# Four score groups in a run, and weight splits at other places, in the attention layers of a float32 block

## The diff under test

It alters only the order of work and of waits. On TensorE the score groups run four at once, then two value projections, then four groups with the first two transposes between and behind them, then the last value projection; value products then run ahead of the transpose two groups on. VectorE and ScalarE follow: the splits of units 9 and 10 move, unit 9 on VectorE and unit 10 on ScalarE to behind the softmax. The hidden layer takes outputs 4 and 5 by feature before the turned ones. The first split of a layer on ScalarE moves behind the high halves of both rows. The norm multiplies by its gain while the root is taken. Unit 20's high half goes ahead of the last root.

```diff
-def ln_scale(dve, m, step, src, t, n):
+def ln_scale(dve, m, step, src, t, n, meanwhile=None):
...
+    if meanwhile is not None:
+        step.done(meanwhile())
     dve.wait_ge(m.ln_rooted, (n - 1) * B + t + 1)
...
+FF2_UNIT_AT = (1, 3, 6, 7)
+FF1_ORDER = (4, 5, 0, 1, 2, 3, 6, 7)
+def hidden_place(f):
+    return FF1_ORDER.index(f) + 1
...
             act.activation(m.ff_t[:, u, :], m.bank[KR_BANKS[u]][:], ACT.Copy).then_inc(m.kr_tok_done, 1)
-            if u == 0:
-                unit(RING)
...
+        unit(RING)
         unit(RING + 1)
...
         exps(0)
         exps(1)
+        exps(2)
         values(0)
-        for g in range(2, 6):
-            exps(g)
+        exps(3)
+        unit(9)
+        exps(4)
+        exps(5)
+        transposed(1)
+        exps(6)
         values(1)
-        exps(6)
-        transposed(1)
         exps(7)
...
         vector_hi(3)
+        unit(10)
...
-            if f % 2:
-                unit(14 + f // 2)
+            if p in FF2_UNIT_AT:
+                unit(U_FF2 + FF2_UNIT_AT.index(p))
         unit(18)
         ln_root(act, m, i * 2 + 4, 0)
         unit(19)
+        unit(20)
         ln_root(act, m, i * 2 + 4, 1)
-        unit(20)
...
         values(0)
-        for g in range(0, SG, 2):
-            if g == 4:
-                values(1)
+        for g in range(4):
             maxima(g)
-            if g == 6:
-                transposed(0)
-            maxima(g + 1)
-            if g == 6:
-                transposed(2)
-            normed(g)
-            normed(g + 1)
-            if g == 0:
-                unit(8)
-            if g == 4:
-                unit(9)
+        normed(0)
+        normed(1)
+        unit(8)
+        normed(2)
+        values(1)
+        normed(3)
+        maxima(4)
+        maxima(5)
+        transposed(0)
+        maxima(6)
+        maxima(7)
+        normed(4)
+        normed(5)
+        transposed(2)
+        normed(6)
         vector_lo(0)
         transposed(4)
+        normed(7)
         vector_lo(1)
         transposed(6)
         vector_lo(2)
+        unit(9)
         vector_lo(3)
         unit(10)
...
-        for pair in range(4):
-            value_rows(pair // 2, pair % 2)
-            scores(2 * pair)
-            if pair == 3:
-                transposed(0)
-            scores(2 * pair + 1)
+        value_rows(0, 0)
+        for g in range(4):
+            scores(g)
+        value_rows(0, 1)
+        value_rows(1, 0)
+        scores(4)
+        scores(5)
+        transposed(0)
+        scores(6)
+        scores(7)
+        transposed(1)
+        value_rows(1, 1)
         for g in range(SG):
-            if g + 1 < SG:
-                transposed(g + 1)
             values(g)
+            if g + 2 < SG:
+                transposed(g + 2)
...
         hidden_by_token(3)
+        hidden_by_feature(4)
+        hidden_by_feature(5)
         hidden_turned(0)
         hidden_turned(1)
-        for f in range(FF1_TOK, FF1_OUTS):
-            hidden_by_feature(f)
-        pe.wait_ge(m.relu_done, i * FF1_OUTS + FF1_TOK)
+        hidden_by_feature(6)
+        hidden_by_feature(7)
+        pe.wait_ge(m.relu_done, i * FF1_OUTS + max(hidden_place(f) for f in range(FF1_TOK)))
```

More of the change, by code:

```diff
@@ L828, in values @@
                            ACT.Copy).then_inc(m.lv_act, 1)
-            unit(9 + u)
         def exps(g):
@@ L883, in act_layers @@
         unit(13)
[L884 to L887, removed]
+        for p, f in enumerate(FF1_ORDER):
+            act.wait_ge(m.ff1_mm, i * FF1_OUTS + p + 1)
+            if p >= 2:
+                act.wait_ge(m.ff_lo_done, i * FF1_OUTS + p - 1)
             for t in range(2):
-                last = act.activation(m.ff_t[:, f % 2, t * B * P:(t + 1) * B * P], pairs(m.bank[FF1_BANKS[f]])[:, t, :],
+                last = act.activation(m.ff_t[:, p % 2, t * B * P:(t + 1) * B * P], pairs(m.bank[FF1_BANKS[f]])[:, t, :],
                                       ACT.Relu, bias=m.ff1_bias_sb[:, bass.ds(i, 1), 2 * f + t])
             last.then_inc(m.relu_done, 1)
-            if f % 2:
-                unit(14 + f // 2)
+            if p in FF2_UNIT_AT:
+                unit(U_FF2 + FF2_UNIT_AT.index(p))
         unit(18)
@@ L1003, in layer_norm @@
             own.wait()
-            ln_scale(dve, m, own, src, t, n)
-            own.done(dve.scalar_tensor_tensor(src, src, m.mean_var[:, t, 0:1], m.rows[:, g, :], ALU.subtract, ALU.mult))
+            ln_scale(dve, m, own, src, t, n, lambda: dve.scalar_tensor_tensor(
+                src, src, m.mean_var[:, t, 0:1], m.rows[:, g, :], ALU.subtract, ALU.mult))
             own.wait()
@@ L1026, in dve_layers @@
             dve.tensor_copy(m.p_lay[:, n, :], m.bank[FF1_TOK_BANKS[n]][:]).then_inc(m.ff1_tok_dve, 1)
-        for f in range(FF1_OUTS):
-            dve.wait_ge(m.relu_done, i * FF1_OUTS + f + 1)
+        for p, f in enumerate(FF1_ORDER):
+            dve.wait_ge(m.relu_done, i * FF1_OUTS + p + 1)
             hi = m.ff_hi[:, 2 * f:2 * f + 2, :].rearrange("p k t -> p (k t)")
-            dve.tensor_copy(hi, m.ff_t[:, f % 2, :]).then_inc(m.ff_hi_done, 1)
-            dve.wait_ge(m.ff_hi_done, i * FF1_OUTS + f + 1)
-            dve.tensor_tensor(m.ff_lo[:, 2 * f:2 * f + 2, :].rearrange("p k t -> p (k t)"), m.ff_t[:, f % 2, :],
+            dve.tensor_copy(hi, m.ff_t[:, p % 2, :]).then_inc(m.ff_hi_done, 1)
+            dve.wait_ge(m.ff_hi_done, i * FF1_OUTS + p + 1)
+            dve.tensor_tensor(m.ff_lo[:, 2 * f:2 * f + 2, :].rearrange("p k t -> p (k t)"), m.ff_t[:, p % 2, :],
                               hi.bitcast(F32), ALU.subtract).then_inc(m.ff_lo_done, 1)
-            if f % 2:
-                unit(14 + f // 2)
+            if p in FF2_UNIT_AT:
+                unit(U_FF2 + FF2_UNIT_AT.index(p))
         unit(18)
@@ L1058, in unit_used @@
     if u < U_FF2:
-        return m.ff1_mm, i * FF1_OUTS + 2 * (u - U_FF1) + 2
+        return m.ff1_mm, i * FF1_OUTS + hidden_place(2 * (u - U_FF1) + 1)
     return (m.ff2_part, i * 3 + u - U_FF2 + 1) if u < LU - 1 else (m.ff2_mm, i * B + B)
@@ L1148, in values @@
                 pe.wait_ge(m.lv_dve, i * 2 + 2)
+            if g == 2:
                 pe.wait_ge(m.lv_act, i * 2 + 2)
@@ L1213, in hidden_by_feature @@
             w_hi, w_lo = unit(U_FF1 + f // 2)
+            if f < FF1_TOK + 2:
+                pe.wait_ge(m.ff1_tok_act, i * 2 + f - FF1_TOK + 1)
             for q in range(2):
@@ L1227, in pe_layers @@
         hidden_by_token(3)
+        hidden_by_feature(4)
+        hidden_by_feature(5)
         hidden_turned(0)
         hidden_turned(1)
-        for f in range(FF1_TOK, FF1_OUTS):
-            hidden_by_feature(f)
-        pe.wait_ge(m.relu_done, i * FF1_OUTS + FF1_TOK)
+        hidden_by_feature(6)
+        hidden_by_feature(7)
+        pe.wait_ge(m.relu_done, i * FF1_OUTS + max(hidden_place(f) for f in range(FF1_TOK)))
         for u, b in ((0, 0), (0, 1), (1, 0), (1, 1), (2, 0), (3, 0), (2, 1), (3, 1)):
             w_hi, w_lo = unit(U_FF2 + u)
-            pe.wait_ge(m.ff_lo_done, i * FF1_OUTS + 2 * u + 2)
+            pe.wait_ge(m.ff_lo_done, i * FF1_OUTS + max(hidden_place(2 * u), hidden_place(2 * u + 1)))
             for k in range(KT):
```

## The computation

```python
for i in range(4):                       # x is 2 x 128 x 512; 16 heads of 64; DF = 2048
    q, k, val = split(h @ W_qkv[i])
    kr = r @ W_r[i]                      # position keys
    AC = einsum('bqhd,bkhd->bhqk', q + u, k)
    BD = einsum('bqhd,khd->bhqk', q + v, kr)
    prob = softmax((AC + BD) / 8)
    vec = einsum('bhqk,bkhd->bqhd', prob, val)
    h = layer_norm(h + vec @ W_o[i], ln1_g[i], ln1_b[i])
    ff = relu(h @ W_ff1[i] + b_ff1[i]) @ W_ff2[i] + b_ff2[i]
    h = layer_norm(ff, ln2_g[i], ln2_b[i])
```

## Baseline

| what | value |
|---|---|
| time before, median of 3 | 1343.55 us (1338.7 to 1345.37) |
| profiled execution: its own time | 1343.32 us |
| its span | 1341.5 us |
| busy: TensorE, VectorE, ScalarE | 1240.2 us (92%), 841.2 us (63%), 690.1 us (51%) |
| chain that ended last, TensorE's share | 73% |
| one layer, 507 to 638 us: TensorE, VectorE, ScalarE busy | 120.50, 96.89, 75.07 us |
| its granted clock, data moved | 0.96, 152 GB/s |
| 532 to 570 us (scores to output projection): TensorE busy | 32.68 of 38.00 us, granted clock 0.91 |
| 570 to 638 us (the rest of the layer): TensorE busy | 62.82 of 68.00 us, granted clock 1.00 |

### Profiler output for the unedited kernel

How to read it: one execution, slowest core, us unless ns; L and a number is a source line. 1 busy time by engine, 2 the same in 40 slices (tenths; PEclk the granted TensorE clock), 3 DMA queues, 4 the chain that set the end, 5 groups by cost and what they waited for, 6 DMA issues and landing times.

```text
span 1341.5 us, 19663 instructions
## 1 busy us (share of the span) xinstructions
PE 1240.2 (92%) x7386; PEld 964.5 (72%) x7386; DVE 841.2 (63%) x1244; ACT 690.1 (51%) x992; POOL 46.8 (3%) x14
## 2 busy tenths in 40 slices
PE   5999999999898999899989998967999999999998
PEld 4875678756786788677967796746667676677675
DVE  4318931188487777777777776774665555665555
ACT  4223752147576447644755575523555554565553
POOL 2200012000400000000000000000000000000000
PEclk9999999999998999899999998986999999999999
DMA  7000030000471446145523542425778887788787
GB/s 290 2 0 1 2 127 0 1 1 2 145 272 64 151 163 227 63 156 174 209 86 136 197 183 94 155 107 208 294 301 342 291 327 295 287 332 324 301 317 262
DMA packets 33273, 231.08 MB, mean 172 GB/s; under 512 B 4176, under 2 KB 4688, under 8 KB 5456
## 3 DMA queue, kind: packets, MB, share of 16 engines
q1 hardware_dynamic: 33232, 230.51, 45.8%
HBM read 229.97 MB, written 0.52 MB: 172 GB/s over the span
## 4 chain that ended last, share of the span: by engine, by line
PE 73%; DVE 12%; ACT 7%; issue 5%; DMA 2%; SPq 0%; DVEq 0%; ACTq 0%
PE bank L76 17%; PE bank L78 16%; PE bank L77 16%; PE bank L1637 10%; PE bank L572 5%; DVE w_lo L94 3%; PE bank L597 3%; ACT w_hi L85 3%; ACT p_lay L834 2%; PE bank L620 2%; PE bank L1599 2%; DVE s_own L503 2%; PE bank L1155 1%; DMA raw<-w_stream 1%; DVE raw L503 1%
## 5 line engine op out<-in xcount | busy, mean ns | idle before, releaser
L94 DVE TENSOR_TENSOR w_lo<-raw,w_hi 128x2048 fp32r<-128x2048 f32 x74 | 170.6, 2306 | 50.6 <-ACT w_hi L85 50.4
L85 ACT ACTIVATE w_hi<-raw 128x2048 fp32r<-128x2048 f32 x78 | 149.4, 1920 | 71.1 <-PE bank L78 70.9
L1350 DVE TENSOR_TENSOR w_lo<-raw,w_hi 128x2048 fp32r<-128x2048 f32 x60 | 137.4, 2291 | 70.7 <-ACT w_hi L1343 70.7
L1343 ACT ACTIVATE w_hi<-raw 128x2048 fp32r<-128x2048 f32 x60 | 115.1, 1918 | 111.6 <-DMA raw<-w_stream 110.7
L1637 PE MATMUL bank<-raw_down,hidden_T 128*128 128x512 f32 x320 | 142.2, 592 | 0.0
L76 PE MATMUL bank<-w_hi,xg_hi 128*128 128x512 f32 x324 | 135.4, 418 | 1.6 <-issue 0.8
L78 PE MATMUL bank<-w_hi,xg_lo 128*128 128x512 f32 x324 | 128.3, 396 | 0.0
L77 PE MATMUL bank<-w_lo,xg_hi 128*128 128x512 f32 x324 | 128.1, 395 | 0.0
L76 PE MATMUL bank<-hT_hi,w_hi 128*128 128x256 f32 x384 | 110.6, 288 | 2.4 <-DVE hT_lo L918 2.4
L78 PE MATMUL bank<-hT_hi,w_lo 128*128 128x256 f32 x384 | 109.7, 286 | 0.0
L77 PE MATMUL bank<-hT_lo,w_hi 128*128 128x256 f32 x384 | 109.6, 286 | 0.0
(11 more groups left out here) (242 smaller groups left out, 2629.3 us busy)
## 6 DMA issues: line engine op xcount, KB each, us to landing
raw<-w_stream SPq DMA_DIRECT2D x135, 1024.0 KB, 5.2
raw_down<-w_stream SPq DMA_DIRECT2D x44, 1024.0 KB, 4.8
raw_up<-w_stream SPq DMA_DIRECT2D x21, 1024.0 KB, 8.8
raw<-ctx_t SPq DMA_DIRECT2D x8, 1024.0 KB, 6.7
rows<-layer_rows SPq DMA_DIRECT2D x4, 1280.0 KB, 6.6
raw<-w_cross SPq DMA_DIRECT2D x4, 1024.0 KB, 6.3
v_all<-mask SPq DMA_DIRECT2D x1, 1024.0 KB, 6.9
x_res<-x SPq DMA_DIRECT2D x1, 512.0 KB, 3.5
```

Of the source, the lines that this page charges most:

```text
L85: act.activation(dst[:].rearrange("p k n -> p (k n)"), m.raw[:, s % RING, :], ACT.Copy).then_inc(m.hi_done[s % RING], 1)
L94: eng.tensor_tensor(l_[:].rearrange("p k n -> p (k n)"), m.raw[:, s % RING, :], h[:].rearrange("p k n -> p (k n)").bitcast(F32), ALU.subtr ...
L1343: act.activation(m.up_hi[s][:].rearrange("p k n -> p (k n)"), m.up_raw[s], ACT.Copy).then_inc(m.up_hi_done[s], 1)
L1350: dve.tensor_tensor(m.up_lo[s][:].rearrange("p k n -> p (k n)"), m.up_raw[s], m.up_hi[s][:].rearrange("p k n -> p (k n)").bitcast(F32), AL ...
```

## Forecast, written ahead of the run

The prediction took TensorE to bound the four layers. Its terms, 6 + 1.3 + 1 = 8.3 us a layer, 8 after some loss, made 32 us: 1343.55 - 32 = 1311.5 us, range 1298 to 1328.

## On the chip

New time over old: 0.9726, so faster.

The kernel after takes 1306.98 us (median of four, 1304.7 to 1307.26) against 1344.44 us before on the same chip (median of four runs). The ratio is 0.9726, with a 95% interval of 0.9696 to 0.9756: 2.7% faster, about 37 us.

The account below looks back on a forecast made before the run.

Parts of the forecast that it names:

- the wait for the first turned copy of the probabilities: Before the value products: the copy is done before the last value projection ends, so 5.2 us a layer goes.
- the attention part: Scores, softmax, value projections and value products, with two weight splits moved: likely 6 us a layer off.
- The pace behind the wait: Value matmuls and transposes after the 5.2 us wait ran at half pace: about 2 us a layer to gain.
- The waits that were to take back 1 us a layer: New TensorE waits on alternating copies and on vectors' high and low halves: about 1 us lost.
- The hidden layer: Two projections put before the turned hidden tiles cover the wait for them: 1.3 us a layer.
- The layer's start: The split moved behind both high halves there gives about 1 us of 1.9.
- What was forecast to stay: The norm's 1.7 us wait behind the split stays; cross attention and experts stay as they are.
- The way to a slower kernel: VectorE late for output projection and hidden tiles, 5.2 us back as waits: about 1352 us; chance of slower 0.03.
- the loss of 1.2 us allowed for shifted splits: In the four layers: some loss to shifted splits lowers the gain from 8.3 to 8 us a layer.

Follow-up runs that it names:

- the attention part of the change alone: Kernel before with only the new order of scores, projections, softmax and splits, and a later wait for ScalarE's last value copy: 1313.04 us, ratio 0.9776.

## Looking back

### Why the prediction was right, and where its sizes were off

**The main cause: the wait for the first turned copy of the probabilities, and the slow clock behind it.** Before, TensorE finished its last scores and one transpose and then stood idle for 5.2 us in each of four layers. VectorE had still to take two norms, a 2.3 us weight split and a row of maxima before it copied the first turned (transposed) probabilities. The end of that chain in the second layer of the kernel before (start us, us, what):

```profile
550.99 2.28 DVE w_lo L94
553.27 0.61 DVE max_lay L949
553.99 0.70 DVE pT_lay L967
554.72 1.12 PE bank L1155 x8
```

The new order ends that: from the first score to the first value product a layer takes 16.4 us instead of 21.7, 21.0 us in all. The value products behind it lost another 8.1 us. With the attention part of the change alone the kernel took 1313.04 us against 1343.41, and TensorE waited 0.5 us in all for that copy instead of 20.7. This is 30.4 of the 37 us.

**The pace behind the wait** was forecast at 2 us a layer and is 1.75. When needless products kept TensorE at work through the same wait, the row of value products fell from 42.5 to 35.5 us in four layers. The work of that row was the same; the granted clock rose from 0.80, 0.73, 0.83 and 0.74 on average in the four layers to 1.00 in each. In the second layer of the kernel before it was 0.50 from 554.7 to 560.7 us, which is 1.2 GHz, and then 1.00, which is 2.4 GHz. The Trainium skill, page "TensorE: Matmul & The Clock Gate", section "Part 1: The HAM clock gate (the "warmup" mystery)", says that a gate halves the clock of an idle array and that activity releases it. The traces agree: the clock was 0.50 behind 5.2 us without work and 1.00 where 4.6 of these 5.2 us were filled with products.

**The waits that were to take back 1 us a layer** did not come, and this is the largest miss within the attention part. The forecast expected the alternating copies and the halves of the vectors to hold TensorE up. The kernel after waits 0.3 us in all for them, and beyond the clock the row of value products lost 1.1 us. So the part measured 5.2 + 1.75 + 0.3 = 7.3 us a layer where 6 were forecast.

**Order or splits.** The forecast took the new order and the moved splits as one. They are two causes. From the first score to the output projection the four layers took 129.2 us before and 100.2 after. With the splits moved in the old order they took 118.0; with the new order and one split straight in front of the first copy and the other behind the second value copy, 112.2. That is 11 us for the splits alone and 17 for the order with the splits ahead, together nearly the 29 measured. The order hides the first copy even with a split in front of it; moving the splits keeps the later copies on time, which otherwise cost 9.1 us of waits and, in two layers, a slower clock (0.86) in the row of value products.

**The hidden layer** was forecast at 1.3 us a layer and gave 0.4. The wait of 1.4 us for the hidden tile did go, as two outputs by feature now cover it. But the turned outputs now come late in the row, only two outputs remain behind them, and the second product must wait for their relu since it needs their bank: 0.96 us a layer that were not there before. The forecast did not look at who waits at the end of the row.

**The layer's start** was forecast at 1 us a layer and gave 1.0 in three layers and nothing in the first. Its wait for the position keys became a longer one for the low half, 5.4 instead of 2.4 us: in the second layer of the kernel after, a weight split of 2.28 us on VectorE (from 496.57 us) stands in front of the two low halves (498.77 us). With ScalarE's split moved and nothing else changed, the layer's start gave 0.65 us a layer in the last three layers.

**What the forecast left out** is the query and key stage, 4.4 us in all. Before, it ran in 22.7 us in the first layer and in 24.0 to 24.2 in the other three, where the granted clock was 0.93 or 0.94; after, it takes 22.7 in all four, at 1.00. Right behind the shorter waits of the layer's start the clock dropped in some layers of some kernels: three of the last three before, two with the splits moved in the old order, one with the attention part alone, one with the needless products, one with ScalarE's split moved alone, and none after or with the two splits put back. The long wait and this stage are thus not tied firmly to each other, and what decides a single drop stays open. Ten executions of the kernel before ranged from 1337.93 to 1345.47 us, with a mean granted clock of 0.978 down to 0.970, so a part of these 4.4 us may be chance.

**What was forecast to stay** did: the wait for the normed rows behind a weight split is 6.9 us in four layers before and after, and the cross attention and the experts together differ by 1.5 us only.

**The way to a slower kernel**, that VectorE would be late for the output projection, did not happen: that stage took 54.1 us before and 54.4 after.

The forecast of 32 us was five short of the 37 measured: 5.1 too little for the attention part (29.1 instead of 24) and 4.4 for the query stage, against 3.5 too much for the hidden layer and 1.0 too much for the start. These come to 5.0 us more; the loss of 1.2 us allowed for shifted splits did not come either, and 1.5 us went outside the layers. That the sum came this near is in part luck, since its terms missed by 9.5 us one way and 4.5 us the other.

### What to carry to other kernels

Where TensorE waits for a chain through two other engines, start that chain early and keep one independent product back to lay over its end; then look at what stands in the other engines' queues in front of each copy, not just the first. An idle stretch costs more than its own length: here 5.2 us of waiting cost 1.75 us more in slow matmuls behind it. When a step is moved later in a row to cover one wait, ask which wait its own result now ends.

### What was not expected of the hardware

More matmuls made the kernel faster: 4.6 us of needless products in each layer took 8.5 us off the whole, 7.0 of them in the value products behind, since they ran in idle time and the clock stayed at 1.00.

The clock also falls while TensorE is at work. In the kernel before, the third layer's query stage began at 638.15 us behind two waits of 1.68 and 0.56 us, and these lines of the kernel before show the waits and the pace (starts 0.12 us apart, then 0.21):

```profile
636.94 0.66 PE L572 MATMUL bank<-ident,ff_t 128*128 128x128 f32 x4 [1.68 <-ACT ff_t L793]
638.15 0.38 PE L76 MATMUL bank<-hT_hi,w_hi 128*128 128x256 f32 x1 [0.56 <-DVE hT_lo L918]
...
638.85 0.28 PE L78 MATMUL bank<-hT_hi,w_lo 128*128 128x256 f32 x1
638.97 0.28 PE L76 MATMUL bank<-hT_hi,w_hi 128*128 128x256 f32 x1
639.08 0.33 PE L77 MATMUL bank<-hT_lo,w_hi 128*128 128x256 f32 x1
639.21 0.41 PE L78 MATMUL bank<-hT_hi,w_lo 128*128 128x256 f32 x1
639.42 0.42 PE L76 MATMUL bank<-hT_hi,w_hi 128*128 128x256 f32 x1
```

The drop came 1 us after work had begun again, and it cost 1.5 us in that stage. After the change one wait of 1.39 us stands there and no drop follows. With ScalarE's split moved alone one wait of 1.72 us stood there, and the clock fell behind it in one of three layers; the same two waits as here were followed by no drop in two of the three layers with the attention part alone.
